# Side tiles ahead of the transposes in each step of an attention kernel's TensorE program

## The edit

In each step of the attention loop TensorE issues the step's side tiles directly behind the scores; they stood behind the weighted values. The other engines' programs are the same.

```diff
             def batch(b):
                 for s, tl in enumerate(tiles(b)):
                     scores(b, s)
+                    side(tl)
                     behind(b, s, TURN, turn_p)
                     behind(b, s, WEIGH, values)
-                    side(tl)
```

## What the kernel has to compute

```python
h = tok(x)                                   # embedding * sqrt(192) + positions
h = h + attn(_layernorm(h))
h = h + ffn(_layernorm(h))

# attn
qkv = (x @ qkv_w.T).reshape(b, n, 3, HEADS, HEAD_DIM).transpose(2, 0, 3, 1, 4)
q, k, v = (qkv[0], qkv[1], qkv[2])
attn = jnp.einsum('bhqd,bhkd->bhqk', q, k) * scale
r_p_k = tab_kv[iv] + tab_kh[ih]
attn = attn + jnp.einsum('bhqd,qkd->bhqk', q, r_p_k) * scale
attn = jax.nn.softmax(attn, axis=-1)
out = jnp.einsum('bhqk,bhkd->bhqd', attn, v)
r_p_v = tab_vv[iv] + tab_vh[ih]
out = out + jnp.einsum('bhqk,qkd->bhqd', attn, r_p_v)
out = out.transpose(0, 2, 1, 3).reshape(b, n, QKV_DIM)
return out @ proj_w.T + proj_b
```

## The kernel as it stood

| what | value |
|---|---|
| time, median of 3 runs | 659.19 us (659.12 to 666.47) |
| span of the profiled execution | 656.5 us |
| PE (matmul) busy | 616.0 us, 94% of the span |
| PEld (weight load) busy | 521.1 us, 79% |
| ACT (ScalarE) busy | 387.7 us, 59% |
| DVE (VectorE) busy | 362.9 us, 55% |
| POOL (GpSimd) busy | 132.8 us, 20% |
| mean granted TensorE clock | 0.977 |
| PE's share of the chain that ended last | 81% |

### Its profile

The page is one execution under the profiler, slowest core; times in us unless marked ns, Lnnn a source line. Parts: engine busy times, 40 slices in busy tenths (PEclk is TensorE's granted clock), DMA queues, the critical chain, the costliest instruction groups (busy, mean ns, idle before and its releaser), DMA issues.

```text
span 656.5 us, 11075 instructions
## 1 busy us (share of the span) xinstructions
PE 616.0 (94%) x3776; PEld 521.1 (79%) x3776; DVE 362.9 (55%) x872; ACT 387.7 (59%) x1020; POOL 132.8 (20%) x129
## 2 busy tenths in 40 slices
PE   4997999999999998999999989999999887899997
PEld 4785787788878887888788878887888776688886
DVE  5223235756774676467746765676567987721120
ACT  3243368766666766676757665767676877333221
POOL 4430212221122112211312221222111352000000
PEclk9998799999999999999999999999999997799999
DMA  8832221040004000400040004000411100000001
GB/s 213 215 68 47 48 54 22 1 86 23 14 1 97 14 13 3 96 14 13 1 97 14 13 3 97 14 12 1 97 23 38 50 1 1 1 13 12 25 12 36
DMA packets 27859, 26.34 MB, mean 40 GB/s; under 512 B 6269, under 2 KB 26564, under 8 KB 27588
## 3 DMA queue, kind: packets, MB, share of 16 engines
q1 hardware_dynamic: 27658, 25.53, 17.2%
q10 hardware_dynamic: 144, 0.07, 0.1%
HBM read 8.29 MB, written 2.36 MB: 16 GB/s over the span
## 4 chain that ended last, share of the span: by engine, by line
PE 81%; DVE 7%; ACT 5%; issue 4%; DMA 2%; SPq 1%; POOL 1%; POOLq 0%; ACTq 0%; DVEq 0%
PE bank L897 27%; PE bank L910 10%; PE bank L979 7%; PE bank L988 7%; PE bank L1006 5%; PE bank L944 5%; PE bank L920 5%; PE bank L1063 5%; DVE OT L567 3%; PE bank L935 3%; PE bank L933 3%; PE bank L934 3%; ACT P L600 2%; DVE negmax L748 1%; ACT WT L617 1%
## 5 line engine op out<-in xcount | busy, mean ns | idle before, releaser
L443 POOL TENSOR_TENSOR P<-P,rden 128x512 f32<-128x512 f32 x96 | 99.9, 1040 | 390.7 <-DVE rden L753 390.7
L567 DVE TENSOR_TENSOR OT<-bank,OT 64x225 f32<-64x225 f32 (+2 forms) x224 | 102.0, 455 | 83.0 <-PE bank L944 78.9
L910 PE MATMUL bank<-K,Q 96*128 96x256 f32 x384 | 106.6, 401 | 6.2 <-issue 3.3
L609 ACT ACTIVATE PT_hi<-bank 128x512 fp32r<-128x512 f32 x96 | 57.4, 598 | 84.6 <-PE bank L920 83.8
L600 ACT ACTIVATE P<-bank,negmax 128x256 f32<-128x256 f32 x192 | 88.6, 466 | 13.2 <-DVE negmax L748 12.0
L748 DVE TENSOR_REDUCE negmax<-bank 128x2 f32<-128x512 f32 x96 | 66.2, 690 | 36.7 <-PE bank L910 34.2
L910 PEld LDWEIGHTS bank<-K,Q 96*128 96x128 f32 x384 | 67.0, 194 | 17.5 <-issue 10.1
L897 PE MATMUL bank<-x_hi,wa_hi 128*128 128x256 f32 x192 | 71.0, 370 | 8.1 <-DVE x_lo L134 8.1
L617 ACT ACTIVATE WT<-bank 32x256 fp32r<-32x256 f32 x192 | 72.3, 376 | 10.7 <-PE bank L935 0.7
L494 ACT ACTIVATE k_pair<-bank 128x512 f32<-128x512 f32 (+4 forms) x96 | 56.3, 597 | 29.9 <-PE bank L897 17.6
L134 DVE TENSOR_TENSOR PT_lo<-bank,PT_hi 128x512 fp32r<-128x512 f32 x96 | 65.0, 677 | 7.3 <-ACT PT_hi L609 7.2
(11 more groups left out here) (92 smaller groups left out, 992.1 us busy)
## 6 DMA issues: line engine op xcount, KB each, us to landing
K<-k_pair SPq DMA_DIRECT2D x16, 384.0 KB, 5.5
Q<-q_pair SPq DMA_DIRECT2D x16, 384.0 KB
Q<-k_pair SPq DMA_DIRECT2D x16, 102.0 KB
out<-OT SPq DMA_DIRECT2D x8, 192.0 KB, 1.9
Q<-k_pair SPq DMA_DIRECT2D x16, 90.0 KB
K<-in_val_rel SPq DMA_DIRECT2D x3, 264.0 KB, 6.6
K<-in_qkw SPq DMA_DIRECT2D x2, 384.0 KB, 7.3
K<-in_qkw SPq DMA_DIRECT2D x4, 192.0 KB, 7.6
```

The lines of the kernel that those rows point to most:

```text
L443: pool.tensor_tensor(P[h % 3][:], P[h % 3][:], rden[:, h % 4, :].unsqueeze(2).to_broadcast([128, TC, S]), ALU.mult).then_inc(probs_scaled, 1)
L567: ins = eng.tensor_tensor(dst, src, dst, ALU.add)
L910: ins = mm(score_bank[h % 2][:, t * S:t * S + S], Q[b.par][:, h, t * 128:t * 128 + 128], K[b.par][0:AUG, h, :], start=True, stop=True)
```

## On the chip

Slower: a run takes 25.9% more time than it did.

The changed kernel takes 832.96 us (827.67 to 836.48, 4 runs) against 659.15 us of the kernel before on the same chip: a ratio of 1.2587, 95% interval 1.2502 to 1.2672. The profiled execution took 833.64 us, its span is 831.8 us.

What follows compares the result with a forecast made beforehand. TensorE was taken to bound the kernel, so new stalls less saved transpose waits, 66 + 5 = 71 us, lengthen the path's end: 728 us, range 692 to 748.

Steps and rivals of the forecast that it cites:

- That TensorE bounds the kernel: Mid-trace, 150 to 550 us: TensorE is the path, its listed waits only 6.4 and 4.7 us.
- The batch: Mid-trace: a batch was taken as some 58 us, with about 1.6 us of TensorE waits in each.
- That a side tile is not emptied before ScalarE's copies and exponentials are done: Attention steps: ScalarE reaches the first side tile 2.2 us behind the weighted values; one is free at 2.8 us.
- The waits it priced by themselves: At side tiles, per batch: queries 2.5 us, keys about 2.5, two bank waits 1.9 each, a later step 1.3.
- The half microsecond saved at the transposes: Before the transposes: 0.5 us of saved waits, set against the new stalls of a batch.
- The sum of the waits, 71 us: Whole kernel: about 11 us in each of six full batches, about 5 in the first and last.
- 0.9 a batch: Output projection: a new stall of 0.9 us per batch behind its last column tile.
- The strongest way to the other side: At the side tiles: four banks hide the later emptying, today's waits vanish, about 640 us; faster by over 2% had 0.04.

## Looking back

### Why the prediction was wrong

The direction was right and the size was not: 728 us was forecast, within 692 to 748, and 832.96 us was measured.

The main cause of the outcome: the changed TensorE fills the side tiles ahead of the transposes and the weighted values, but ScalarE and VectorE still empty them behind those. TensorE waits at the next step's side tiles, its idle time grows by 100.5 us, and its clock falls for that waiting (mean 0.977 to 0.858), so that the same matmuls take 74.8 us more. Together they are the 175.3 us by which the span grew. With the side tiles moved ahead in ScalarE's and VectorE's lists too, and TensorE's changed order kept, the kernel took 664.43 us in the median of 10 runs (ratio to the kernel before 0.997 to 1.0078 at 95%), with a clock of 0.967 in the profiled one. With the old TensorE order and waits put into six steps of a batch, it took 871.59 us at 0.816.

Point by point:

- That TensorE bounds the kernel, and that it waits for almost nothing before: right. It idled for 40.5 of 656.5 us, and what it gained in idle time and in longer matmuls is what the span gained. The batch was misread, with nothing in the sum hanging on it: the keys wait for x at 189.95, 255.55 and 319.53 us, so a batch is about 65 us long and not 58.
- That a side tile is not emptied before ScalarE's copies and exponentials are done, some 2.2 us behind the weighted values: right, and shown. The trace after has ScalarE at the filled query tiles at 442.28, 2.2 us behind the weighted values, which end about 440.12.
- The waits it priced by themselves: near. The row products waited up to 2.4 us for the queries, 2.05 on the mean of eight (2.5 forecast), the row and column products up to 2.0 for a bank (1.9 forecast), the keys up to 3.1 for x, 2.3 on the mean (2.5 forecast). The half microsecond saved at the transposes came to almost nothing: 8.3 us of such waits before, 7.7 after.
- The sum of the waits, 71 us, was mis-sized: idle time grew by 100.5. It followed ScalarE's list and hardly VectorE's. The transposes of x waited 11.6 us for the normalised rows (3.1 before), which VectorE makes behind the side tile of the step ahead, and the value tiles 7.3 us for the bank of the output projection; neither had a term. The row and column parts of the values waited 9.0 us for banks that VectorE empties (0.2 before). The wait of the output projection grew from 2.8 to 13.5 us, and 0.9 a batch was allowed for it. With ScalarE's list alone put in TensorE's order, these waits on VectorE stayed (18.6 us at the output projection, 11.4 at the transposes of x, 7.3 at the value tiles, 8.9 at the parts of the values) and the kernel took 732.87 us.
- The step that failed outright: the sum ended with the waits and took the matmuls at the length that they had before, and gave no reason. They grew by 74.8 us. Even with 100.5 us for the waits, the sum would have given 656.5 + 100.5 = 757 us. The trace before shows what was left out: TensorE waits 2.1 us up to 548.57 us, and from 549.5 to 555 us its clock is at 0.50. The scores computed three times over in eight steps of the changed kernel, which gives TensorE something to do in its stalls, brought the clock back to 0.962 and all other matmuls from 576.8 to 523.5 us (509.4 before), and the kernel was faster with that added work, 803.71 us. That the clock follows the waiting, and not the order, is shown by this run, by the one with all three lists in one order and by the one with the old order and waits.
- The strongest way to the other side, four banks that hide the later emptying, at about 640 us: not what happened. The bank waits are among the largest. Its price was misread too: the two waits that it lets vanish, 6.4 and 4.7 us from 150 to 550 us, would leave 645 us of the span; 640 takes their 8.3 and 8.1 us over the whole span. Four banks do suffice when all three engines keep one order.

What is left open: why the forced waits cost 107.6 us in matmuls and the change only 74.8, at nearly the same idle time (146.2 and 141.0 us). The forced waits are fewer and longer: 48 with 121.3 us in all, 4.8 at the longest, where the change has 61 at its side tiles with 108.1 us, 3.3 at the longest. Which matmuls come behind a wait may matter as well; the scores grew by 34.4 us in the one and 7.4 in the other. Neither was tried by itself.

### What to carry to other kernels

Where several engines work through one list of tiles in order, the order of the list is one thing: moved only on the engine that fills, as here, the fill runs ahead into banks that nobody has come to yet (832.96 us); moved on those that empty too, it cost nothing that could be measured. Read from the trace what the emptying engine still has ahead of the tile, and do so for each emptying engine, down to the small items such as a normalisation. And where the engine at the bound starts to wait, price its clock too: in this kernel 100.5 us of short waits brought 74.8 us of slower matmuls.

### What the hardware showed

Between 440 and 475 us of the kernel after, TensorE waited four times for 1.45 to 2.35 us, with work in between, and behind each wait its clock went to 0.50 and then back to 1.00. Not every wait did that: behind one of 2.52 us that ended at 411.64 the clock stayed at 1.00 up to the next wait. In the kernel before, the few waits from 150 to 540 us, of at most 1.7 us, left it at 1.00 in every window of 10 us, and the wait of 2.1 us up to 548.57 was followed by 0.50. The Trainium skill has the direction ("TensorE: Matmul & The Clock Gate", section "Part 1: The HAM clock gate (the "warmup" mystery)"): "the default state is throttled, and activity releases the throttle." The trace agrees: behind the wait that ends at 443.49, the clock is at 0.50 from 444.5 to 446.5, and with TensorE busy all the while it is at 1.00 by 449.

Half speed does not cost every matmul the same. The groups of the transposes and of the row products in the kernel after:

```profile
L920 PE MATMUL bank<-ident,P 128*128 128x128 f32 x384 | 74.3, 325 | 7.8 <-POOL P L443 7.7
...
L979 PE MATMUL bank<-q_pair,key_rel_sb 128*64 128x90 f32 x272 | 45.0, 333 | 27.5 <-ACT q_pair L494 16.4 <-ACT k_pair L494 11.1
```

A transpose took 277 ns on the mean before and 325 after. A row product, which reads the queries with a stride, took 334 and 333, although it runs in stretches at half speed: the twenty from 443.49 us on took 3.28 us, most of them at 0.50, where the twenty at 338.63 us took 3.31 us at 1.00 before. Some other limit than the clock sets its length; which, no run here shows.
